# Key tiles weighed in pairs, three buffers of probabilities, values packed at 17 columns for a head

## The edit

A weighing of key tile `kt` may start only when tile `kt | 1` has left ScalarE, and in the planner an odd tile's weighing comes ahead of everything else. `probs` has three buffers in turn. A head's values begin every 17 columns; the 32 columns that TensorE loads for a head still begin at the head, and now take in the columns of the next one. The planner's cost of a weighing has a constant of 100 in place of 120.

```diff
+PB = 3
+VW = HD + 1
         if k == "score":
...
-            if self.tiles >= 3 and js[0] == 0 and self.probs[self.tiles % 2] is None:
+            if js[0] == 0 and self.probs[self.tiles % PB] is None:
                 return None
         if k == "weigh":
             n, kt = ev[1:]
-            if ("exp", n, kt) not in d:
+
+            if ("exp", n, kt | 1) not in d:
                 return None
-            return max(d["exp", n, kt] + self.HOP, self.o_free + self.HOP if kt == 0 else 0.0)
+            return max(d["exp", n, kt | 1] + self.HOP, self.o_free + self.HOP if kt == 0 else 0.0)
...
-            end = self.use("pe", ready, 4 * cols / 2.4 + 120)
+            end = self.use("pe", ready, 4 * cols / 2.4 + 100)
...
         if name == "weigh":
-            return 0
+            return -1 if ev[2] % 2 else 0
...
-        v_ext = [sba("v_self", [P, QT, H, 2 * HD]), sba("v_cross", [P, ET, H, 2 * HD])]
-        probs = [sba(f"probs{i}", [P, G, S]) for i in range(2)]
+        v_ext = [sba("v_self", [P, QT, H * VW + HD]), sba("v_cross", [P, ET, H * VW + HD])]
+        probs = [sba(f"probs{i}", [P, G, S]) for i in range(PB)]
...
+        def by_head(v):
+
+            return v[:, :, 0:H * VW].rearrange("p t (h e) -> p t h e", e=VW)
...
-                    js = score_groups(kind, kt)[-1]
-                    pe.wait_ge(a_free, NO.a["score", n, kt, js, True] + 1)
+
+                    js = score_groups(kind, kt | 1)[-1]
+                    pe.wait_ge(a_free, NO.a["score", n, kt | 1, js, True] + 1)
                     for j in range(G):
-                        last = nc.tensor.matmul(o_bank[32 * j:32 * (j + 1), q0:S], v_ext[kind][:, kt, G * u + j, :],
-                                                probs[NO.tile[n, kt] % 2][:, j, q0:S], start=(kt == 0), stop=(kt == key_tiles(kind) - 1))
+                        at = VW * (G * u + j)
+                        last = nc.tensor.matmul(o_bank[32 * j:32 * (j + 1), q0:S], v_ext[kind][:, kt, at:at + 2 * HD],
+                                                probs[NO.tile[n, kt] % PB][:, j, q0:S], start=(kt == 0), stop=(kt == key_tiles(kind) - 1))
...
-                    nc.scalar.activation(v_ext[kind][:, 2 * pair:2 * pair + 2, :, 0:HD],
+                    nc.scalar.activation(by_head(v_ext[kind])[:, 2 * pair:2 * pair + 2, :, 0:HD],
...
-                    if js[0] == 0 and tile >= 2:
-                        sc.wait_ge(pv_done, tile - 1)
+                    if js[0] == 0 and tile >= PB:
+                        sc.wait_ge(pv_done, tile - PB + 1)
```

More of the change, by code:

```diff
@@ L98, in __init__ @@
         self.done = {}
-        self.probs = [0.0] * 2
+        self.probs = [0.0] * PB
         self.o_free = 0.0
@@ L315, in place @@
             first = js[0] == 0
-            self.a_job(pe, self.act(len(js) * keys), ready, (self.probs[self.tiles % 2] or 0.0) + self.HOP if first else 0.0)
+            self.a_job(pe, self.act(len(js) * keys), ready, (self.probs[self.tiles % PB] or 0.0) + self.HOP if first else 0.0)
             if last:
                 d["exp", n, kt] = self.a_slots[-1]
-                self.probs[self.tiles % 2] = None
+                self.probs[self.tiles % PB] = None
                 self.tiles += 1
@@ L325, in place @@
             cols = S if kind else S - kt * P
-            end = self.use("pe", ready, 4 * cols / 2.4 + 120)
+            end = self.use("pe", ready, 4 * cols / 2.4 + 100)
             d[ev] = end
             tile = sum(key_tiles(x[1]) for x in UNIT_LIST[:n]) + kt
-            self.probs[tile % 2] = end
+            self.probs[tile % PB] = end
             if (b, kind, u, kt) == (B - 1, 0, UNITS - 1, QT - 1):
@@ L779, in _ @@
                     pool.wait_ge(const_made, 13)
-                    nc.gpsimd.memset(v_ext[1][:, :, :, HD:HD + 1], 1.0).then_inc(const_made, 1)
-                    nc.gpsimd.memset(v_ext[1][:, :, :, HD + 1:], 0.0).then_inc(const_made, 1)
+                    nc.gpsimd.memset(by_head(v_ext[1])[:, :, :, HD:VW], 1.0).then_inc(const_made, 1)
+                    nc.gpsimd.memset(v_ext[1][:, :, H * VW:], 0.0).then_inc(const_made, 1)
                     pool.wait_ge(const_in, 16 * N_LOADS)
@@ L1042, in _ @@
                     tile = NO.tile[n, kt]
-                    if js[0] == 0 and tile >= 2:
-                        sc.wait_ge(pv_done, tile - 1)
+                    if js[0] == 0 and tile >= PB:
+                        sc.wait_ge(pv_done, tile - PB + 1)
                     at = NO.a[ev]
                     sc.wait_ge(a_full, at + 1)
-                    nc.scalar.activation(probs[tile % 2][:, js[0]:js[-1] + 1, q0:S],
+                    nc.scalar.activation(probs[tile % PB][:, js[0]:js[-1] + 1, q0:S],
                                          a_bank[at % AS][:, 0:len(js) * (S - q0)].rearrange("p (j t) -> p j t", j=len(js)), ACT.Exp,
@@ L1164, in _ @@
                     nc.vector.memset(ones_rows(k_stack[0]), ONE_PAIR).then_inc(const_cast, 1)
-                    nc.vector.memset(v_ext[0][:, :, :, HD:HD + 1], 1.0).then_inc(const_cast, 1)
-                    nc.vector.memset(v_ext[0][:, :, :, HD + 1:], 0.0).then_inc(const_cast, 1)
+                    nc.vector.memset(by_head(v_ext[0])[:, :, :, HD:VW], 1.0).then_inc(const_cast, 1)
+                    nc.vector.memset(v_ext[0][:, :, H * VW:], 0.0).then_inc(const_cast, 1)
                 elif k == "more_constants":
```

## What the kernel has to compute

```python
B, S, SE, D, H, HD, E, FF, K = 4, 512, 1024, 256, 16, 16, 8, 1024, 2

def _attn(q_in, k_in, v_in, wq, bq, wk, bk, wv, bv, wo, bo, causal):
    Q = (q_in @ wq + bq).reshape(Bq, Sq, H, HD)
    Kp = (k_in @ wk + bk).reshape(Bq, Sk, H, HD)
    V = (v_in @ wv + bv).reshape(Bq, Sk, H, HD)
    scores = jnp.einsum('bqhd,bkhd->bhqk', Q, Kp) / jnp.sqrt(jnp.float32(HD))
    if causal:
        scores = jnp.where(mask, scores, -jnp.inf)
    a = jax.nn.softmax(scores, axis=-1)
    o = jnp.einsum('bhqk,bkhd->bqhd', a, V).reshape(Bq, Sq, Dm)
    return o @ wo + bo

x = _layernorm(x + _attn(x, x, x, ..., True), ln1_g, ln1_b)
x = _layernorm(x + _attn(x, encoder_output, encoder_output, ..., False), ln2_g, ln2_b)
x = _layernorm(x + _moe(x, ...), ln3_g, ln3_b)
```

## Baseline

| what | before |
|---|---|
| median of 3 runs (lowest to highest) | 1180.87 us (1179.87 to 1184.22) |
| time of the profiled execution, and its span | 1181.22 us, 1179.3 us |
| mean granted TensorE clock | 0.946 |
| busy: PE / ACT / DVE / POOL | 1042.2 / 587.2 / 564.3 / 390.6 us |
| 500 to 700 us, busy: PE / ACT / DVE | 189.5 / 123.1 / 136.0 us |
| 880 to 1179 us (experts), busy: PE | 281.8 of 299 us |
| exponentials (L1048, ACT), mean of one | 592 ns, 688 of them |
| maxima (L1099, DVE), mean of one | 1171 ns, 352 of them |
| PE weight loads waiting for the exponentials: L946 (a free `a_bank`) / L961 (finished probabilities) | 107.1 / 39.8 us |

### One profiled run, no edit

One profiled execution on the slowest core, in us unless ns is written; L12 is line 12 of the kernel. 1 busy time (PEld: TensorE's weight loads), 2 busy tenths in 40 slices (PEclk: granted clock), 3 DMA queues, 4 the chain that ended last, 5 costly groups with the idle time before them and its releaser, 6 DMA issues. The chain is left out here.

```text
span 1179.3 us, 18967 instructions
## 1 busy us (share of the span) xinstructions
PE 1042.2 (88%) x6318; PEld 599.2 (51%) x6319; DVE 564.3 (48%) x905; ACT 587.2 (50%) x1199; POOL 390.6 (33%) x536
## 2 busy tenths in 40 slices
PE   3889879799999899989999999998439999999976
PEld 1444534233334444334533333421429999999965
DVE  2244442667776574666576767780311211111116
ACT  1245455157675456656556666677043444444422
POOL 5877476383000079000062510207021111111104
PEclk9889998899999899899999999999559999999988
DMA  6695543521400631120451313002121303223324
GB/s 179 220 277 175 153 125 102 172 86 55 124 12 2 170 112 54 44 53 2 117 196 55 81 55 81 2 2 101 45 95 54 103 23 113 105 102 122 101 82 146
DMA packets 61342, 114.86 MB, mean 97 GB/s; under 512 B 9313, under 2 KB 44897, under 8 KB 58849
## 3 DMA queue, kind: packets, MB, share of 16 engines
q1 hardware_dynamic: 42368, 62.76, 19.3%
q0 software_dynamic: 15104, 48.80, 11.9%
q10 hardware_dynamic: 3808, 2.49, 0.7%
HBM read 70.08 MB, written 43.56 MB: 96 GB/s over the span
## 5 line engine op out<-in xcount | busy, mean ns | idle before, releaser
L1099 DVE TENSOR_REDUCE max_q<-v_slot 128x1 f32<-128x1024 f32 (+3 forms) x352 | 398.8, 1171 | 158.3 <-PE v_slot L919 82.9
L1048 ACT ACTIVATE probs<-a_bank 128x512 f32<-128x512 f32 (+1 forms) x688 | 361.6, 592 | 199.1 <-PE a_bank L946 135.4
L946 PE MATMUL a_bank<-q_stack_cross,k_stack_cross 99*128 99x512 bf16 x512 | 166.5, 387 | 16.0 <-DMA q_stack_cross<-max_t 10.6
L919 PE MATMUL v_slot<-k_stack_cross,q_stack_cross 96*128 96x512 bf16 x512 | 152.8, 386 | 9.6 <-DVE max_q L1099 7.1
L1439 ACT ACTIVATE hidden<-a_bank,b 128x128 f32<-128x128 f32 x216 | 79.3, 367 | 152.5 <-PE a_bank L1387 138.4
L961 PE MATMUL o_bank<-probs,v_cross 128*32 128x512 f32 x1024 | 138.1, 612 | 4.3 <-ACT probs L1048 1.4
L1395 PE MATMUL v_slot<-stack_or_weights,hidden 128*128 128x256 f32 x576 | 130.3, 379 | 0.0
L946 PEld LDWEIGHTS a_bank<-q_stack_cross,k_stack_cross 99*128 99x128 bf16 x512 | 46.7, 98 | 142.7 <-ACT probs L1048 86.1
L811 POOL CAST max_p<-max_q 128x16 bf16<-128x16 f32 x32 | 6.4, 200 | 332.5 <-DVE max_q L1099 332.5
L1350 POOL DMA_INDIRECT token_out<-y_row,to_i x36 | 34.5, 959 | 240.7 <-DVE y_row L1532 240.7
L1395 PEld LDWEIGHTS v_slot<-stack_or_weights,hidden 128*128 128x128 f32 x576 | 106.6, 190 | 13.0
(11 more groups left out here) (218 smaller groups left out, 1184.9 us busy)
## 6 DMA issues: line engine op xcount, KB each, us to landing
stack_or_weights<-in_e_w SPq DMA_DIRECT2D x16, 1024.0 KB, 7.8
parts_scratch<-parts POOLq DMA_DIRECT2D x40, 384.0 KB, 3.1
stack_or_weights<-parts_scratch SPq DMA_DIRECT2D x16, 768.0 KB, 7.3
k_stack_cross<-parts_scratch SPq DMA_DIRECT2D x16, 768.0 KB, 7.9
parts_scratch<-parts POOLq DMA_DIRECT2D x40, 256.0 KB, 3.2
q_stack_cross<-parts_scratch SPq DMA_DIRECT2D x8, 768.0 KB, 10.9
parts_scratch<-parts POOLq DMA_DIRECT2D x40, 128.0 KB, 2.9
x_slots<-slots_in SPq DMA_DIRECT2D x38, 129.0 KB, 2.1
```

The source lines that it names most:

```text
L919: last = nc.tensor.matmul(slot[:, half * S:(half + 1) * S], lhs, k_stack[1][0:KR, G * u + j, half * S:(half + 1) * S], start=True, stop=True)
L946: last = nc.tensor.matmul(bank[:, i * cols:(i + 1) * cols], lhs, q_stack[kind][0:KM, G * u + j, q0:S], start=True, stop=bool(kind))
L1048: nc.scalar.activation(probs[tile % 2][:, js[0]:js[-1] + 1, q0:S], a_bank[at % AS][:, 0:len(js) * (S - q0)].rearrange("p (j t) -> p j t", ...
L1099: nc.vector.tensor_reduce(most, rows, X, ALU.max, negate=True).then_inc(v_free, 1)
```

## Expected

The prediction took the matrix engine (PE) to bound attention: 96 pairs at 0.17 us save 16 us, about 2 us goes back to waits, so 14 us come off the end, giving 1167 us, range 1152 to 1181 us.

## Timing with the edit

Run time went up by 2.4%.

| | before | after |
|---|---|---|
| median (lowest to highest), 10 runs each | 1180.35 us (1177.39 to 1184.59) | 1208.46 us (1203.02 to 1217.45) |
| ratio, 95% interval | 1 | 1.0241 (1.0211 to 1.0271) |
| span of the profiled execution | 1179.3 us | 1202.2 us |

The kernel became slower by 2.4%, some 28 us. The forecast was 1167 us, with a range that ends at 1181.

The account below looks back on a forecast made before the run.

Parts of the forecast that it names:

- That pairs save time at the edges of the weighings: Attention's weighings: each costs a fixed 0.24 us; a pair drops the lead-in and most of 0.15 us, 0.17 us x 96.
- That PE sets the pace, so that its saving comes off the end: Attention, 500 to 700 us: PE busy 189.5 us, ScalarE 123.1, VectorE 136.0, so PE time saved mostly shortens the kernel.
- gave back 2 us of what it won: Attention: about 2 of the 16 us return where PE already waits on others, so 14 us reach the end.
- That the third buffer lets exponentials run during a pair: Attention: a third buffer lets the next tile's exponentials run during a pair's 2 us; a tile needs 2.4 of 2.84 us.
- That packing costs nothing: Values for the weighings: packed, they shorten no instruction, and the copy that writes them has the same elements.
- That a new order may shift several us either way: Attention: the whole order of the stage is planned anew, which can shift the time several us either way.
- The way named to the other side, 1205 us: 64 cross pairs: last exponential uncovered, PE waits 0.59 us each, 38 us against 14 won; slower by over 0.5% had 0.11.

## Review

### Why the prediction was wrong

**Main cause.** Weighing in pairs makes PE silent towards ScalarE and VectorE for 1.95 us at a time instead of 1.1 us. In cross-attention both have much to do: in the period of 2.84 us that a key tile takes before, ScalarE's four exponentials fill 2.23 us and VectorE's two maxima 2.36 us. With three score banks and two slots for maxima they run dry during the pair (idle for 1.58 and 1.53 us, where 0.61 and 0.48 us was seen over a single weighing), and then PE waits for them in small pieces. With pairs put into the otherwise unchanged order of before, the kernel took 1204.8 us, against 1176.6 us for the same kernel without pairs: two key tiles of the steady part took 5.88 us instead of 5.67 us. With the exponentials and maxima of cross-attention cut to half their length the same step cost 8.5 us (1170.7 against 1162.2 us), and the steady part gained, 5.43 against 5.67 us. In the changed kernel itself PE's waits for the two engines grew by 24.8 us, about as much as the pairs had saved (23.9 us). The loss on top of that is 17.2 us more of waits for transfers and 8.5 us more at the lower clock. The transfers belong to the new order: with its weighings made single again, 14.5 of these 17.2 us were already there.

**That pairs save time at the edges of the weighings, ahead of one and behind it, where PE streams nothing: right, and under-sized.** The forecast took 0.17 us a pair, 16 us. The trace shows 23.9 us, 0.25 us a pair: a cross pair hands over after 1.86 us, where two single weighings took 2.00 us and a second lead-in of 0.09 us. In these rows the whole fixed cost of the second weighing went. The Trainium skill, TensorEngine Tiling (Array Packing), Key Properties, says that a change of tiling mode drains the TensorE. By that rule a pair has one such change in and out instead of two, and the trace agrees with it. No run here separates such a drain from the weight loads at a weighing's edges.

**That PE sets the pace, so that its saving comes off the end: this is the step that failed.** The forecast read busy times over 200 us, 189 us for PE against 123 and 136 us, and gave back 2 us of what it won. In the steady cycle of cross-attention ScalarE was busy for 79% and VectorE for 83% of the time, and what kept PE fed was the short pause between their jobs. Waits elsewhere than at the weighings grew by 40.9 us in attention, against 23.9 us saved.

**That the third buffer lets exponentials run during a pair: right for the buffer, wrong for what was short.** The exponentials had a place to write but too few scores to read. Mostly two score jobs stand between the odd tile's last one and its pair (61 of 64 cross pairs). They are at most 1.2 us of work for a pause of 1.95 us. Three buffers with packed values and without pairs took 1176.6 us, no difference from before (ratio 0.9986, 0.9961 to 1.0010).

**That packing costs nothing: right**, by the same run.

**That a new order may shift several us either way: mis-sized, and at nothing in the sum.** With single weighings and three buffers, a planner's constant of 100 in place of 120 alone took the kernel from 1176.6 to 1189.3 us. The new order with its weighings made single again took 1203.1 us. The costs do not add up: pairs in the old order 1204.8 us, singles in the new order 1203.1 us, pairs in the new order 1208.5 us. Either step alone costs most of the loss. With pairs given, planning anew brought nothing; with the new order given, pairs gain 27.0 us at the edges of the weighings and lose 29.9 us again, of which 23.3 us are waits for ScalarE and VectorE.

**The way named to the other side, 1205 us, by 0.59 us of uncovered exponential in front of each cross pair:** near in time by luck, wrong in place. PE's idle time in front of the weighings fell, from 4.3 + 1.4 us to 3.3 + 0.7 us. The waits sit at the matmuls of the scores and of the maxima's scores behind the pairs, and at transfers.

**The clock** was left out of the sum. The time at the lower of the two levels (1.2 GHz) rose from 58 to 89 us in attention, worth 8.5 us. The Trainium skill, TensorE: Matmul & The Clock Gate, What's actually happening, says that the gate follows how busy PE has been recently. The trace agrees in direction: PE had 102.5 us without a matmul under way in attention after, 83.4 us before. The runs do not isolate it: with half-length jobs and single weighings the lower clock cost 31.3 us in attention, although PE had only 73 us without a matmul under way.

**What stays open.** Of the 45.7 us of waits that pairs added elsewhere than at the weighings in the order of before, 36.7 us were waits for ScalarE and VectorE, and 11.2 us waits for GpSimd, mostly at the transposes of the maxima, which lost the weighing that had filled the time until the casts were ready; the rest fell by 2.2 us. With half-length jobs the waits for the two engines fell to 9.6 us, but 7.0 us of waits for transfers appeared. These parts rest on releases that the profile infers. How the effect divides between ScalarE and VectorE was not tested: a try to fill the third score bank before each pair (1214.8 us) put the score behind a maximum that waited for VectorE. Why the new order makes PE wait longer for transfers was not tested either.

### What to carry to other kernels

A job that feeds nobody is also the pause in which other engines live from their buffers: before making it longer, compare its length with the work that the banks in front of it hold (here 1.95 us against at most 1.2 us). Compute each engine's load over one steady cycle, not over a stage with other work in it; where two of them come to some 80% of the cycle, as here 79% and 83%, time saved by regrouping the pacing engine's work is likely to return as waits. Where a greedy planner writes the order, run the plan's change and the kernel's change apart: 20 ns in a cost moved this kernel by 12.8 us.

### What the runs showed of the hardware

A weighing, 32-column matmuls loaded into the four strips of the array, costs a fixed 0.24 us at its edges beside full-width matmuls, at both lengths read (0.36 us for 128 columns, 1.00 us for 512, of which 0.21 and 0.85 us are streaming, and 0.09 us ahead of the longer one). Directly behind one another the second costs nothing of it: 1.86 us for two, of which 1.71 us is streaming. Stationary operands at starts of 68-byte steps, with the neighbour's values in the unused columns, weighed as fast as ones at 128-byte steps with zeros (137.1 against 138.1 us busy).
